# K transposed by DMAs instead of TensorE, the first y tile loaded at another place, and a new order of weight pieces, in an eight-core recurrent layer

## The diff under test

K is transposed by a DMA from KF into new buffers KT and KTL, which lie in the memory of pj, one transfer per slot (`kturn`); TensorE's `ktr` is gone, and `k2` reads the new buffers and stands after `norm`. The load of y of super tile 0 moves into the last iteration. A weight piece is asked for in every second slot in place of every third, in the order of `ORDER`, and up to 18 of them in place of 16. In the second stage the first 56 matmuls of `pjs` stand ahead of `wom(0)`. A few steps of the start change places.

```diff
+    KT = [sb(f"KT{i}", 4 * FH, BF16, pj_region(2 * i, 2 * i + 2)) for i in range(2)]
+    KTL = sb("KTL", 4 * FH, BF16, pj_region(14, 16))
...
+    ORDER = list(range(16)) + [18, 19, 16, 17] + list(range(20, 32))
     ASKED = [0]
     for k in range(4 * (NS - 1)):
-        ASKED.append(min(ASKED[-1] + (2 if k >= 4 * (NS - 2) else k % 3 == 1), 16))
+        ASKED.append(min(ASKED[-1] + (2 if k >= 4 * (NS - 2) else 1 - k % 2), 18))
+
+    def ktok(s):
+        return KTL if s == NS - 1 else KT[s % 2]
...
-        def ktr(c):
-            kf = tok(KF[c // 4 % 2], c, 4)
-            for k in range(4):
-                m = e.transpose(TB[:, k * P:(k + 1) * P], kf[:, k, :], identb)
-            m.then_inc(p_kt, 1)
...
                 if ca:
-                    e.wait_ge(v_yb, ca)
-                ktr(ca)
-                if ca:
                     e.wait_ge(v_at, ca)
...
                 group("g")
                 e.wait_ge(v_yn, ca + 1)
+                e.wait_ge(v_k2, ca + 1)
                 state(ca)
-                e.wait_ge(v_k2, ca + 1)
+                if ca:
+                    e.wait_ge(v_yb, ca)
                 ytr(ca)
...
             if s == 0:
 
+                pjs(0, 0, 28)
+                pjs(1, 0, 28)
                 wom(0)
                 wom(1)
-                pjs(0, 0, 28)
-                pjs(1, 0, 28)
                 pjs(0, 28)
                 pjs(1, 28)
...
         def k2(c):
-            e.tensor_tensor(out=tiles(K2[c % 2], H, DKH), in0=tiles(TB, H, DKH),
+            s, lo = c // 4, c % 4 * FH
+            if c % 4 == 0:
+                for i in range(4):
+                    e.wait_ge(d_kt[i], 16 * (s + 1))
+            if c >= 2:
+                e.wait_ge(p_st, c - 1)
+            e.tensor_tensor(out=tiles(K2[c % 2], H, DKH), in0=tiles(ktok(s)[:, lo:lo + FH], H, DKH),
                             in1=KGC[:].unsqueeze(2).to_broadcast([P, H, DKH]), op=ALU.mult
-                            )._wait_ge(p_kt, c + 1).then_inc(v_k2, 1)
+                            ).then_inc(v_k2, 1)
...
-                k2(ca)
                 att(ca)
...
                 norm(ca)
+                k2(ca)
                 if s == NS:
                     hmul(4 * i + 2)
                 sbd(ca)
...
         def fload(n):
 
+            n = ORDER[n]
...
+        sdm(NCH - 4)
+        e.wait_ge(v_k2, NCH - 4)
         for n in range(ASKED[-1], 20):
             fload(n)
-
-        sdm(NCH - 4)
...
-        for j in range(6, 9):
+        for j in (6, 8):
             fload(16 + j)
...
         e.wait_ge(v_yb, NCH)
+        fload(16 + 7)
         for j in range(10, 14):
             fload(16 + j)
...
+        def kturn(s, i):
+
+            e.wait_ge(v_kf, 4 * s + i + 1)
+            if s and i == 0:
+                e.wait_ge(v_k2, 4 * (s - 1) + 1)
+            e.dma_start_transpose(
+                out=ktok(s)[:].rearrange("p (c x) -> p c x", x=FH)[:, :, i * P:(i + 1) * P],
+                in_=KF[s % 2][:, i * SW:(i + 1) * SW]).then_inc(d_kt[i], 16)
+
...
         def yload(s):
             if s:
                 e.wait_ge(p_wo, 8 * s)
+            else:
+
+                e.wait_ge(v_at, NCH - 4)
+                e.wait_ge(v_k2, NCH - 4)
...
+                if s < NS:
+                    kturn(s, i)
                 if c - 3 < NCH:
                     if ASKED[c - 12] < ASKED[c - 11]:
 
-                        e.wait_ge(d_fc[ASKED[c - 11] - 1], 16)
+                        e.wait_ge((d_fc + d_pj)[ORDER[ASKED[c - 11] - 1]], 16)
                     xturn(c - 3)
...
                 ystore(4 * (s - 1) + i)
+                if s == NS and i == 0:
+                    yload(0)
...
         xrload(1)
-        yload(0)
```

More of the change, by code:

```diff
@@ L131, in build_program @@
     OT = [sb(f"OT{i}", FH, F32, a_t2) for i in range(3)]
-    assert a_t2[0] <= a_t1[0]
+    assert a_t2[0] <= a_t1[0] and NS % 2 == 0
     RL = [sb(f"RL{i}", FH, BF16, a_t1) for i in range(2)]
@@ L153, in build_program @@
     d_xt = [sem(f"d_xt{i}") for i in range(2)]
+    d_kt = [sem(f"d_kt{i}") for i in range(4)]
     d_xl, d_yl = sem("d_xl"), sem("d_yl")
@@ L156, in build_program @@
     d_out = [sem(f"d_out{i}") for i in range(3)]
-    p_xt, p_kt, p_sc, p_ca, p_g, p_o, p_st, p_yt, p_lg = [
-        sem("p_" + n) for n in ("xt", "kt", "sc", "ca", "g", "o", "st", "yt", "lg")]
+    p_xt, p_sc, p_ca, p_g, p_o, p_st, p_yt, p_lg = [
+        sem("p_" + n) for n in ("xt", "sc", "ca", "g", "o", "st", "yt", "lg")]
     v_bn, v_xr, v_k2, v_at, v_qf, v_kf, v_dn, v_rc, v_yn, v_sb, v_yb, v_su, v_nl = [
@@ L642, in act_program @@
             phi(1, "q", i)
-        if NX0 > 8:
-            xnorm0(8)
         for s in range(1, NS):
@@ L652, in act_program @@
                 phi(s, "k", i)
+                if NX0 > 8 and s == 1 and i == 0:
+                    xnorm0(8)
                 if cn < NCH and s == 1:
@@ L823, in dve_program @@
         xrcopy(4)
+        bn(6)
         xrcopy(5)
-        bn(6)
         bn(7)
@@ L1074, in sp_program @@
             xload(c)
-        e.wait_ge(d_xb[1], 32)
+        e.wait_ge(d_xb[0], 32)
         for c in range(6, 8):
             xload(c)
+        e.wait_ge(d_xb[3], 32)
+        for i in range(4):
+            kturn(0, i)
         for c in range(8, min(12, NCH)):
```

## The program it belongs to

```python
xn = layernorm(x)                              # x: (8, 4096, 1024)
q, k, v = phi(xn @ W_Q.T), phi(xn @ W_K.T), xn @ W_V.T   # 8 heads of 64, phi(u) = elu(u) + 1
# token by token, with S and z carried, gamma = sigmoid(decay_log) per head:
S = gamma * S + outer(k_t, v_t);  z = gamma * z + k_t
out_t = (S.T @ q_t) / (z . q_t + 1e-6)
s = (out * sigmoid(xn @ W_g_w.T + W_g_b)) @ W_O.T
y = relu(xn @ W_fc.T)**2 @ W_proj.T            # hidden width 4096
# five steps of mem = 0.9*mem + y - (mem > 1), spikes counted, divided by 5
result = x + s * silu(spikes)
```

## Baseline

| | before |
|---|---|
| time, median of 3 runs | 1259.48 us |
| profiled execution, its own time | 1258.03 us |
| its span (slowest core, 4) | 1256.5 us |
| TensorE (PE) busy | 1212.5 us, 96% |
| VectorE (DVE) busy | 685.3 us, 55% |
| ScalarE (ACT) busy | 377.8 us, 30% |
| GpSimd (POOL) busy | 218.1 us, 17% |
| granted TensorE clock, mean of the slowest core | 0.994 |
| xturn (XN to XRA, XRB), median from issue to landing | 3.1 and 3.2 us |
| a piece of fc / of pj, median from issue to landing | 7.7 / 24.2 us |

### Its profile

How to read it: one execution, slowest core, us unless ns; L and a number is a source line. 1 busy time by engine, 2 the same in 40 slices (tenths; PEclk the granted TensorE clock), 3 DMA queues, 4 the chain that set the end, 5 groups by cost and what they waited for, 6 DMA issues and landing times.

```text
span 1256.5 us, 18083 instructions; the slowest of 8 cores (1250.0 to 1256.5 us)
## 1 busy us (share of the span) xinstructions
PE 1212.5 (96%) x6569; PEld 582.9 (46%) x6690; DVE 685.3 (55%) x1085; ACT 377.8 (30%) x640; POOL 218.1 (17%) x295
## 2 busy tenths in 40 slices
PE   5889999999989999999999999999999999999997
PEld 3545555555434444444444444444444444444444
DVE  4466666667617544653464355436544654564366
ACT  4666667643311131023103301320131023003200
POOL 3254454434101100110010011001100110010011
PEclk9999999999989999999999999999999999999999
DMA  8776667569972201220221012002201220121011
GB/s 163 200 170 168 161 169 167 121 151 162 177 155 67 68 17 51 68 66 2 68 68 51 34 51 85 18 34 67 68 17 51 68 68 1 68 68 51 1 51 59
DMA packets 66376, 105.12 MB, mean 84 GB/s; under 512 B 29681, under 2 KB 38258, under 8 KB 64242
## 3 DMA queue, kind: packets, MB, share of 16 engines
q1 hardware_dynamic: 59808, 81.94, 21.9%
q0 software_dynamic: 6336, 22.02, 11.0%
q10 hardware_dynamic: 146, 0.00, 0.0%
HBM read 90.31 MB, written 29.36 MB: 95 GB/s over the span
## 4 chain that ended last, share of the span: by engine, by line
PE 89%; DMA 6%; issue 2%; DVE 2%; ACT 1%; POOL 1%; SPq 0%; DVEq 0%; ACTq 0%; POOLq 0%
PE pb L375 35%; PE pb L356 33%; PE pb L273 10%; PE pb L404 4%; PE pb L286 3%; DMA YBF<-yb_s 2%; DMA XB<-x_tok 1%; DMA wv_sb<-wv 1%; DMA XRB<-XN 1%; PE pb L301 1%; DMA yb_s<-YB 1%; PE pb L322 1%; DMA fc_sb<-fc 1%; PE pb L333 1%; PE pb L293 0%
## 5 line engine op out<-in xcount | busy, mean ns | idle before, releaser
L375 PE MATMUL pb<-pj_sb,HF 128*128 128x512 bf16 x1976 | 443.9, 380 | 2.1
L356 PE MATMUL pb<-XRF,fc_sb 128*128 128x512 bf16 x1756 | 385.9, 379 | 1.9
L375 PEld LDWEIGHTS pb<-pj_sb,HF 128*128 128x128 bf16 x2016 | 197.6, 98 | 239.1 <-issue 2.2
L750 DVE TENSOR_TENSOR HF<-RL,pb 128x512 bf16<-128x512 bf16 x256 | 175.8, 687 | 232.5 <-ACT RL L593 232.5
L356 PEld LDWEIGHTS pb<-XRF,fc_sb 128*128 128x128 bf16 x1792 | 175.3, 98 | 211.4
L593 ACT ACTIVATE RL<-pb 128x512 bf16<-128x512 f32 x256 | 153.1, 598 | 322.6 <-PE pb L356 315.3
L1012 POOL TENSOR_TENSOR OT<-OT,XO 128x512 f32<-128x512 f32 x63 | 79.7, 1265 | 810.6 <-DVE OT L780 810.6
L765 DVE SCALAR_TENSOR_TENSOR AC<-pb,AC 128x512 bf16<-128x512 f32 x252 | 173.9, 690 | 7.6
L598 ACT ACTIVATE TG<-AC 128x512 bf16<-128x512 bf16 x63 | 39.6, 629 | 435.4 <-DVE AC L765 435.4
L761 DVE TENSOR_SCALAR AC<-pb 128x512 bf16<-128x512 f32 x63 | 43.5, 691 | 164.4 <-PE pb L375 164.4
L404 PE MATMUL pb<-wo_sb,YBF 128*128 128x512 bf16 x250 | 66.4, 387 | 5.6 <-DMA YBF<-yb_s 5.3
(11 more groups left out here) (95 smaller groups left out, 842.4 us busy)
## 6 DMA issues: line engine op xcount, KB each, us to landing
XB<-x_tok SPq DMA_DIRECT2D x32, 512.0 KB, 5.0
XO<-x_tok SPq DMA_DIRECT2D x64, 256.0 KB, 3.1
out<-OT SPq DMA_DIRECT2D x63, 256.0 KB, 2.2
fc_sb<-fc POOLq DMA_DIRECT2D x16, 512.0 KB, 7.7
pj_sb<-pj POOLq DMA_DIRECT2D x16, 512.0 KB, 24.2
XRF<-xr_s SPq DMA_DIRECT2D x7, 1024.0 KB, 4.7
xr_s<-XRB SPq DMA_DIRECT2D x4, 1024.0 KB, 4.8
xr_s<-XRA SPq DMA_DIRECT2D x4, 1024.0 KB, 5.8
```

What stands on the lines that cost most here:

```text
L356: m = e.matmul(fbank(f), fc[:, (ft * 8 + dk) * P:(ft * 8 + dk + 1) * P], xr[:, dk * SW:(dk + 1) * SW], start=dk == 0, stop=dk == 7)
L375: m = e.matmul(bank[3 + n % 3], HF[:, ft * SW + t * CH:ft * SW + (t + 1) * CH], pj[:, ft * D + d * FH:ft * D + (d + 1) * FH], start=ft == ...
L750: e.tensor_tensor(out=HF[:, ft * SW:(ft + 1) * SW], in0=RL[f % 2][:], in1=fbank(f), op=ALU.mult)._wait_ge(a_rf, f + 1).then_inc(v_h, 1)
```

## Expected

TensorE was taken to bound both the first 329 us (32 chunks) and the hand-over near 360 us. The sum was 1259.5 - 8.3 - 7 + 11 = 1255 us, 8 in 10 between 1246 and 1270.

## On the chip

Change in run time: +1.4%.

| | before | after |
|---|---|---|
| time, median | 1258.9 us (4 runs) | 1280.18 us (4 runs) |
| ratio after to before, 95% interval | | 1.0142 [1.0106, 1.0179] |
| profiled execution, its own time | 1258.03 us | 1284.61 us |
| its span, slowest core | 1256.5 us | 1283.0 us |
| median of the eight spans | 1253.6 us | 1259.2 us |

The runs after the change took 1271.52, 1275.75, 1284.61 and 1416.09 us; in the last one a whole die ran at a lower clock: it is in the median of 1280.18 us and not in the ratio. So the kernel became 1.4% slower, about 18 us.

What follows compares the result with a forecast made beforehand.

Steps and rivals of the forecast that it cites:

- The failed step: DMA queues in the chunk stage: share rises from 0.69 to 0.85 to 0.95, K lands in time, nothing charged.
- the hand-over: Start of the second half near 360 us: the gap before wom and its slow-clock matmuls go, 8.3 us less.
- The road to slower that was named: First-stage chunks: k2 or transposed x late in fuller DMA queues, 0.6 us net each, 19 us, 1270 us; slower 0.28.
- The late k2: Each first-stage chunk: k2 after norm makes state start about 0.35 us later, some 11 us in all.
- 4 us net in 32 chunks: First stage: 7 us saved by taking K's transposes off TensorE, 11 us lost by state starting later.

## Review

### Why the prediction was wrong

It said 1255 us, 4 us less, and gave 45% to faster; 18 us more were measured (1.0142).

**The main cause: the 32 DMA transposes of K slow the other transfers that the first stage waits for, and at times land late themselves.** With K put back on TensorE and everything else left changed, the kernel took 1255.65 us, ratio 1.0003 to before. With the transfers then added again, into buffers that nobody reads, it took 1271.31 us, ratio 1.0107. So the transfers alone cost about 13 of the 18 us. The two runs were made on different chips, so this goes by their ratios; on one and the same chip the changed kernel with no transfer of K at all took 1260.57 us, 10.7 less than with transfers that nobody reads. The rest, 0.35 points, is what waiting for K itself may add, but it lies within the intervals of the two ratios. In the profile of the change VectorE on the slowest core stood still 10.50 us for a store of y and 10.23 us for the last transfer of K, which took 27.75 us; TensorE stood behind both, and that core ended 24 us after the median one.

**The failed step: the transfers of K were charged nothing, because K "has about 9 us to land" and the DMA share was put at 0.85 to 0.95.** Three things were wrong with it.
- It took the DMA share of 200 to 290 us, 0.69, for the whole stage. Growth there was less than estimated (0.79 to 0.84 on the eight cores, for an estimate of 0.85 to 0.95). But in the four chunks of super tile 6 (271 to 305 us on core 4) it was 0.99 already before the change, and from 290 to 330 us 1.00. In those four chunks the transfers that nobody reads cost the mean core 4.3 us (38.0 for 33.7), more than in the 20 chunks before them (3.2).
- It counted only K's own deadline. The last four transfers did miss it on most cores (medians of 8.4 to 26.8 us), but only one core of the eight stood still for K. The transfers also delay others: with nobody waiting for K, a store of y of 128 KB took 20.14 us, and the chain of the slowest core ran through it.
- It left out the issue. Each transfer holds SyncE's queue for about 1.2 us, and the first four stand ahead of loads of x and held it 5.22 us. The first stage was 7.7 us late by chunk 4 (mean of the cores), where the share had not been full (0.65 and 0.79 on core 4 from 34 to 66 and from 66 to 100 us). Not all of that is K's: on one chip chunk 4 came at 97.7 us with the hand-over alone changed, at 101.6 with K by DMA under the old schedule of pieces, and at 103.6 with K on TensorE under the new one.

The road to slower that was named, K or x late in fuller queues, is near to the one that happened; what it did not name is the stores of y. It was sized as a steady 0.6 us per chunk, and slower had a chance of 0.28; it came as a late start, as longer chunks near the end and as a long stall on one core or another. The time is that of the slowest of eight, so a stall that hits one core counts in full: the median core lost about 6 us in the profile, the slowest 26.5.

**The hand-over was right in kind, 8.3 us forecast, 5.4 measured** (1250.0 us, ratio 0.9957, with that part alone on the kernel before). Gap and slow-clock matmuls are gone and pieces of pj land in time. What was missed is that the early load of y competes with the stores of y: one of them took 19.91 us in place of 8.3 to 9.1, and the last three chunks take 29.0 us in place of 25.2.

**The late k2 was right: state 0.35 us later forecast, 0.36 measured in one chunk, and chunks grew from 8.41 to 8.53 us where 4 us net in 32 chunks had been forecast.** Without any transfer of K the changed kernel took 233.3 us from chunk 4 to chunk 31 (mean of the cores), with K on TensorE again 229.6, so the 0.12 us add up there to 3.7. The ratios of these two kernels, 1.0005 and 1.0003, do not show that; they were measured on two chips.

**The schedule of pieces had no term at all.** With K on TensorE the difference between the hand-over alone (0.9957) and all else changed (1.0003) is 0.46 points, about 6 us, and the fifth chunk comes 6 us later (103.6 for 97.7 us); the schedule, the piece of pj held back to the end and the shifted steps of the start are in it together. With K by DMA the old schedule gains nothing (1274.18 us, 1.0149): the pieces not asked for early meet the last transfers of K, one of which took 26.18 us. So 5 us won at the hand-over and 6 lost by the rest cancel, and the transfers of K remain.

**What stays open.** Which resource makes transposes and weight pieces slow one another was not found, and how much of the 13 us is the issue in SyncE's queue and how much the traffic was not separated. That the two slow one another is shown: kept from being in flight together, the last four transfers landed in 2.3 us (median on the slowest core) in place of 26.8, but the pieces and transfers then waited for each other, and the time was 1273.68 us (ratio 1.014) all the same.

### What to carry to other kernels

Moving 0.22 us per chunk from TensorE to DMAs pays only if the queues have room wherever the transfers run, and that is read from the DMA share of each stretch, not from the middle alone. Ask of a new transfer not only whether it lands in time but whose transfer lands behind it, and what its issue holds up in its own queue. On eight cores the slowest sets the time, so an added transfer that is harmless on the median core can still cost its worst case.

### What the runs showed of the hardware

A transposing transfer of 128 KB takes more of the DMA engines than its bytes suggest. The rows of the SyncE queue on core 4 (packets, MB, share of 16 engines' span), with K transposed by TensorE again, with transfers of K and weight pieces kept apart, and for the change:

```profile
q1 hardware_dynamic: 59808, 81.94, 22.0%
```

```profile
q1 hardware_dynamic: 77216, 86.14, 24.0%
```

```profile
q1 hardware_dynamic: 77216, 86.14, 25.3%
```

With the spans of core 4 (1251.3, 1261.6 and 1258.6 us) these are 275.3, 302.8 and 318.4 us. With the 4.20 MB of K, kept apart from the pieces, the queue takes 27.5 us more, 6.5 us per MB, where its mean is 3.4; in the packet records 19.3 of the 27.5 are the packets of 256 B that K adds (4.6 us per MB), the rest is other packets of the queue. Beside weight pieces it takes 43.1 us more. The Trainium skill, in "Advanced Engine Details and Errata", section "X-Bar Transpose (TRN2)", says that transposing DMAs are as fast as regular ones. This case does not bear that out: in engine time per byte by the numbers above, and in landing time a transposing transfer of 128 KB took 2.3 us when no piece was beside it, a plain store of 128 KB (OT) 1.7.

The slowing is all-round while it lasts: from about 322 us on core 1 after the change, 4 KB packets of weights took up to 8.2 us each in the packet records, beside transposes of the same moment. Before the change no core had more than 7 packets over 3 us; after it six of eight cores had 12 to 38 of them; with K on TensorE again there were none, and with transfers and pieces kept apart none on six cores and 7 on the other two together.
